# Expert weights of each block: from three VectorE copies to transfers of the sync queue

### What is the reference?

```python
def _L0_ffn_ref(x, ln_g, ln_b, w_r, b_r, W1, b1, W2, b2):
    ...
    logits = jnp.einsum('btd,ed->bte', h, w_r) + b_r
    topk_vals, topk_idx = jax.lax.top_k(logits, K)
    gates = jax.nn.softmax(topk_vals, axis=-1)
    hf = h.reshape(B * T, d)
    hid = jax.nn.gelu(jnp.einsum('nd,edf->nef', hf, W1) + b1, approximate=False)
    expert_stack = jnp.einsum('nef,efd->ned', hid, W2) + b2
    ...
    mixed = jnp.sum(gathered * gates_flat[:, :, None], axis=1).reshape(B, T, d)
    return x + mixed
```

### Which lines change?

The three copies of VectorE and the read of the expert's number there are gone. The sync queue reads the number of the expert and issues three transfers, from the same SBUF tables into buffers in SBUF that now form a ring of four blocks (WR). Weights of block t-4 are issued behind the rows of block t; a buffer is reused once the block four before has gone through Gelu and the addition of b2. TensorE, ScalarE and VectorE wait on the transfers' semaphores instead of on the copies.

```diff
--- before.py
+++ after.py
@@ -75,6 +75,7 @@
 ROWS = 16
 XR = 8
 YR = 8
+WR = 4
 
 
 def attention_and_experts_kernel(nc, x, emb, mask_u, W_DQ, W_UQ, W_QR, W_DKV, W_UK, W_UV, W_KR, W_VR, W_O,
@@ -129,6 +130,7 @@
         s = {name: ctx.enter_context(nc.semaphore(name)) for name in TILE_SEMS + STEP_SEMS + BLOCK_SEMS + OTHER_SEMS}
         row_in = [ctx.enter_context(nc.semaphore(f"row_in{k}")) for k in range(ROWS)]
         xs_in = [ctx.enter_context(nc.semaphore(f"xs_in{k}")) for k in range(XR)]
+        ws_in = [ctx.enter_context(nc.semaphore(f"ws_in{k}")) for k in range(WR)]
         y_out = [ctx.enter_context(nc.semaphore(f"y_out{k}")) for k in range(UNROLL)]
         y12_in = [ctx.enter_context(nc.semaphore(f"y12_in{k}")) for k in range(YR)]
 
@@ -234,9 +236,9 @@
         xs = sb("xs", [P, XR, W])
         y_idx = sb("y_idx", [P, U], U32)
         xsT = sb("xsT_b", [P, 2, P])
-        w1s = sb("w1s", [P, 2, F])
-        b1s = sb("b1s", [P, 2, FC])
-        b2s = sb("b2s", [P, U, D])
+        w1s = sb("w1s", [P, WR, F])
+        b1s = sb("b1s", [P, WR, FC])
+        b2s = sb("b2s", [P, WR, D])
         hid = sb("hid_b", [P, 2, FC, P])
         ysb = sb("ysb", [P, U, D])
         y12 = sb("y12", [P, YR, 2, D])
@@ -478,6 +480,14 @@
                 r = sp.value_load(block_row[0:1, t:t + 1], min_val=0, max_val=E * STRIDE + (SPARE - 1) * P)
                 sp.dma_start(xs[:, t % XR, :], listed_x[bass.ds(r, P), :]).then_inc(xs_in[t % XR], 16)
 
+            def load_weights(t):
+                e = sp.value_load(block_e[0:1, t:t + 1], min_val=0, max_val=E - 1)
+                if t >= WR:
+                    sp.wait_ge(s["hid"], t - WR + 1)
+                    sp.wait_ge(s["y"], t - WR + 1)
+                for to, at, n in ((w1s, w1, F), (b1s, b1c, FC), (b2s, b2_bc, D)):
+                    sp.dma_start(to[:, t % WR, :], at[:, bass.ds(e * n, n)]).then_inc(ws_in[t % WR], 16)
+
             def load_slots(i):
                 if i >= YR:
                     sp.wait_ge(s["mixed"], i - YR + 1)
@@ -494,8 +504,13 @@
 
             sp.wait_ge(s["listed0"], 16 * 2 * CUTS[0])
             sp.wait_ge(s["blocks"], 1)
+            sp.wait_ge(s["w1_in"], 16)
+            sp.wait_ge(s["b2_in"], 16)
+            sp.wait_ge(s["prep_v"], PREP_CENTRE)
             for t in range(NA):
                 load_block(t)
+                if t >= XR - WR:
+                    load_weights(t - (XR - WR))
 
             sp.wait_ge(s["list_ends"], 1)
             for k in range(E):
@@ -516,6 +532,8 @@
                         put(i)
                         if i + YR < CUTS[0]:
                             load_slots(i + YR)
+            for t in range(NB - (XR - WR), NB):
+                load_weights(t)
             for i in range(2 * (NB - SLOTS0 - 2), CUTS[0]):
                 put(i)
                 if i + YR < CUTS[0]:
@@ -685,10 +703,10 @@
                 if within(t, FFN1):
                     n, b = t - FFN1, (u - FFN1) % 2
                     pe.wait_ge(s["xsT"], n + 1)
-                    pe.wait_ge(s["w1_copy"], n + 1)
+                    pe.wait_ge(ws_in[n % WR], 48 * (n // WR + 1))
                     reused(pe, "hid", n)
                     for c in range(FC):
-                        last = pe.matmul(pt[:, b * 512 + c * P:b * 512 + (c + 1) * P], w1s[:, b, c * P:(c + 1) * P],
+                        last = pe.matmul(pt[:, b * 512 + c * P:b * 512 + (c + 1) * P], w1s[:, n % WR, c * P:(c + 1) * P],
                                          xsT[:, b, :], start=True, stop=True)
                     last.then_inc(s["hid_ps"], 1)
                 if within(t, FFN2):
@@ -845,10 +863,11 @@
                 if within(t, FFN1):
                     n, b = t - FFN1, (u - FFN1) % 2
                     act.wait_ge(s["hid_ps"], n + 1)
+                    act.wait_ge(ws_in[n % WR], 48 * (n // WR + 1))
                     reused(act, "y_ps", n)
                     for c in range(FC):
                         last = act.activation(hid[:, b, c, :], pt[:, b * 512 + c * P:b * 512 + (c + 1) * P], ACT.Gelu,
-                                              bias=b1s[:, b, c:c + 1])
+                                              bias=b1s[:, n % WR, c:c + 1])
                     last.then_inc(s["hid"], 1)
 
             for t in range(STEPS_C):
@@ -1282,14 +1301,6 @@
                 dve.tensor_tensor(at, at, xn2[:, b, :], ALU.add).then_inc(s["res"], 1)
 
             def step_c(t, u):
-                if within(t, 0):
-                    b = u % 2
-                    e = dve.value_load(block_e[0:1, bass.ds(t, 1)], min_val=0, max_val=E - 1)
-                    reused(dve, "hid", t)
-                    reused(dve, "y", t, U)
-                    dve.tensor_copy(b2s[:, u % U, :], b2_bc[:, bass.ds(e * D, D)])
-                    dve.tensor_copy(w1s[:, b, :], w1[:, bass.ds(e * F, F)])
-                    dve.tensor_copy(b1s[:, b, :], b1c[:, bass.ds(e * FC, FC)]).then_inc(s["w1_copy"], 1)
                 if within(t, FFN1):
                     n = t - FFN1
                     dve.wait_ge(xs_in[n % XR], turn(n, XR) + 16)
@@ -1301,9 +1312,10 @@
                 if within(t, FFN2):
                     n, b, b4 = t - FFN2, (u - FFN2) % 2, (u - FFN2) % U
                     dve.wait_ge(s["y_ps"], n + 1)
+                    dve.wait_ge(ws_in[n % WR], 48 * (n // WR + 1))
                     if n >= U:
                         dve.wait_ge(y_out[b4], turn(n, U))
-                    dve.tensor_tensor(ysb[:, b4, :], pj[:, b * 512:b * 512 + P], b2s[:, b4, :],
+                    dve.tensor_tensor(ysb[:, b4, :], pj[:, b * 512:b * 512 + P], b2s[:, n % WR, :],
                                       ALU.add).then_inc(s["y"], 1)
 
             for t in range(STEPS_C):
```

### Where does the old version spend its time?

How to read it: one execution, slowest core, us unless ns; L and a number is a source line. 1 busy time by engine, 2 the same in 40 slices (tenths; PEclk the granted TensorE clock), 3 DMA queues, 4 the chain that set the end, 5 groups by cost and what they waited for, 6 DMA issues and landing times. The chain is left out here.

```text
span 556.1 us, 13030 instructions
## 1 busy us (share of the span) xinstructions
PE 420.3 (76%) x2884; PEld 302.2 (54%) x2884; DVE 421.6 (76%) x1830; ACT 366.2 (66%) x1362; POOL 304.3 (55%) x344
## 2 busy tenths in 40 slices
PE   0062798888778788878888787558599999997782
PEld 0041455555444455545554454447589888986772
DVE  1161789899999999999999998646777766567774
ACT  0010698888777787988887787636366666775561
POOL 5777456564676656565655556557644444543342
PEclk9995999999999999999999999958899999999997
DMA  5911000000000000000000002012222222245452
GB/s 138 309 48 42 7 10 7 11 10 7 12 24 17 20 16 17 15 16 16 16 16 12 19 12 54 16 34 73 64 54 64 72 76 78 68 141 157 137 146 86
DMA packets 34556, 29.69 MB, mean 53 GB/s; under 512 B 9336, under 2 KB 29632, under 8 KB 34480
## 3 DMA queue, kind: packets, MB, share of 16 engines
q1 hardware_dynamic: 26784, 17.74, 11.8%
q0 software_dynamic: 6368, 11.04, 6.6%
q10 hardware_dynamic: 1328, 0.06, 0.2%
HBM read 16.81 MB, written 12.01 MB: 52 GB/s over the span
## 5 line engine op out<-in xcount | busy, mean ns | idle before, releaser
L850 ACT ACTIVATE hid_b<-pt,b1s 128x128 f32<-128x128 f32 x284 | 81.0, 368 | 62.4 <-PE pt L691 62.4
L438 POOL DMA_INDIRECT slots_y<-ysb,y_idx x71 | 69.6, 980 | 86.6 <-DVE ysb L1306 84.8
L691 PE MATMUL pt<-xsT_b,w1s 128*128 128x128 f32 x568 | 81.6, 288 | 24.4 <-ACT xsT_b L843 14.3
L691 PEld LDWEIGHTS pt<-xsT_b,w1s 128*128 128x128 f32 x568 | 71.2, 197 | 34.6 <-ACT xsT_b L843 17.9
L699 PE MATMUL pj<-w,hid_b 128*128 x568 | 76.9, 279 | 0.4 <-ACT hid_b L850 0.4
L361 POOL DMA_INDIRECT listed_x<-hn_all,pos_all x64 | 63.6, 994 | 21.1 <-issue 15.8
L699 PEld LDWEIGHTS pj<-w,hid_b 128*128 128x128 f32 x568 | 70.9, 196 | 0.6 <-issue 0.6
L741 ACT ACTIVATE prob<-sc,nmax,norm_w 128x128 f32<-128x128 f32 x128 | 56.9, 463 | 8.0 <-DVE nmax L996 8.0
L600 PE MATMUL pt<-pT_b,vt 128*64 128x512 f32 x128 | 35.4, 625 | 32.3 <-ACT pT_b L825 32.3
L1290 DVE COPY b2s<-b_bc 128x128 f32 x71 | 18.2, 257 | 41.0 <-issue 24.9
L392 POOL TENSOR_TENSOR probn<-prob,linv 128x512 f32<-128x512 f32 x32 | 33.3, 1039 | 25.9 <-DVE linv L1157 25.7
(11 more groups left out here) (226 smaller groups left out, 1140.2 us busy)
## 6 DMA issues: line engine op xcount, KB each, us to landing
xs<-listed_x SPq DMA_DIRECT2D x71, 65.0 KB, 1.9
y<-slots_y SPq DMA_DIRECT2D x32, 128.0 KB, 2.8
w<-in_L_ffn_W SPq DMA_DIRECT2D x1, 2048.0 KB, 10.5
out<-res_all SPq DMA_DIRECT2D x32, 64.0 KB
slots_y<-ysb,y_idx POOLq DMA_INDIRECT x71
listed_x<-hn_all,pos_all POOLq DMA_INDIRECT x64, 2.3
listed_x<-spare SPq DMA_DIRECT2D x15, 65.0 KB
uval_all<-in_L_tok_mask_u,words_T POOLq DMA_INDIRECT x32, 2.4
```

The source lines that it names most:

```text
L438: pool.indirect_dma_start(slots_y, bass.IndirectOffsetOnAxis(ap=y_idx[:, n % U:n % U + 1], axis=0), ysb[:, n % U, :], None).then_inc(y_out ...
L691: last = pe.matmul(pt[:, b * 512 + c * P:b * 512 + (c + 1) * P], w1s[:, b, c * P:(c + 1) * P], xsT[:, b, :], start=True, stop=True)
L850: last = act.activation(hid[:, b, c, :], pt[:, b * 512 + c * P:b * 512 + (c + 1) * P], ACT.Gelu, bias=b1s[:, b, c:c + 1])
```

### What were the times without the change?

| | |
|---|---|
| time, median of 3 runs | 558.1 us (557.1 to 558.63) |
| time of the profiled execution | 557.86 us |
| its span in the profile | 556.1 us |
| mean granted TensorE clock | 0.96 of full speed |
| busy: TensorE matmul | 420.3 us (76%) |
| busy: VectorE | 421.6 us (76%) |
| busy: ScalarE | 366.2 us (66%) |
| busy: GpSimd | 304.3 us (55%) |
| moved by DMA | 29.69 MB, mean 53 GB/s |

### What was predicted before the run?

The sync queue was taken to become the limit: +13, +32, +19 and perhaps 5 us, sum +69 us, with VectorE's saving swallowed. Forecast 622 us, range 590 to 655; slower 0.94.

### Faster or slower?

New time over old: 1.2202, so slower.

| | before | after |
|---|---|---|
| time, median | 557.7 us (557.1 to 558.63, 4 runs) | 679.1 us (678.45 to 685.73, 4 runs) |
| ratio to before | | 1.2202, 95% interval 1.2124 to 1.228 |
| span of the profile | 556.1 us | 677.3 us |
| busy: TensorE matmul | 420.3 us | 447.5 us |
| busy: VectorE | 421.6 us | 378.1 us |

The change makes the kernel 22% slower. VectorE is busy 43.5 us less, as it should be, and the span is 121.2 us longer.

The account below looks back on a forecast made before the run.

Parts of the forecast that it names:

- VectorE paces the mixing stretch, and its relief is worth 8 to 14 us: Mixing blocks: copies and expert read leaving VectorE save about 0.6 us in some 14 blocks, perhaps 0.2 us in earlier ones.
- the work on the sync queue rises by 1.9 us a block: Sync queue, each block: a second value load (about 0.75 us) and three issues (about 0.4 us each) more, 3.0 us in all.
- what that makes by stretches: Expert blocks: queue limits, +13 us over 18 issues, +32 us over 24, +19 us over ten mixing blocks, perhaps 5 us for stops.
- the padding stores and the four last weight loads: Padding stores (8 us) and weight loads after the loop: they now stop TensorE too, perhaps 5 us.
- the spacing of the row loads behind the padding stores: Second stretch, 24 issues in 38.8 us: blocks were taken to pass at 1.7 us each.
- VectorE's saving is swallowed: Whole kernel: the 8 to 14 us saved on VectorE do not show, because VectorE no longer limits.
- the transfers may add queueing: Weight transfers, 322 KB a block: they may add queueing; no size was given.

### Why was the prediction wrong?

The direction was right, and so was the main mechanism; the size was not: 622 us (590 to 655) was forecast, 679.1 us was measured, +121 us against a forecast +64.

**The main cause.** The sync queue issues its transfers one after the other, and each weight transfer takes 0.64 us of it (0.50 for the issue, 0.14 for address work), whatever it carries. Three of them, a value load of 0.76 us (the read of the expert's number) and the row load with its own value load make 3.7 us a block, where TensorE had needed about 2.1 us for one (2.7 in the mixing stretch, the last part of the kernel, in which output tiles are mixed too). From block 8 on the queue has no lead left, and TensorE waits for weights: in most blocks it starts about 1.9 us after the block's last transfer was issued. Shown by runs: the same 322 KB in one transfer took 607.8 us, three transfers with a quarter of W1 took 682.6 us, three full ones 679.1 us. So the number of issues sets the time and the bytes do not. Seven buffers instead of four took 675.8 us, so the depth of the ring does not set it either; with four the queue waited for a free buffer 4.3 us in all.

**Step: VectorE paces the mixing stretch, and its relief is worth 8 to 14 us.** Right in kind, too small. With neither copies nor transfers the kernel took 539.6 us against 557.8, a gain of 18.2 us. That VectorE's copies were what the matmuls waited for is shown by the same run: without them the idle time ahead of the matmuls (0.59 us) is gone. The profile had named ScalarE's xsT_b as the end of that wait, but the matmuls need the xsT_b of one step earlier, and without the copies they start (494.87 us) before that instruction does (495.08 us). The step looked mainly at the mixing stretch. But the first loads for mixing came 11.2 us earlier too (479.43 against 490.67 us): nearly two thirds of the gain lies ahead of that stretch, where most blocks took 2.07 to 2.25 us and fall to about 1.9 us. Within it the gain is held down by the queue: even without weight loads it issues only one row load in 3.1 us there, and TensorE comes to wait for rows. The prediction knew of these 3.1 us, but did not count them against the relief.

**Step: the work on the sync queue rises by 1.9 us a block.** This is the step that failed. It took 0.4 us for each issue with its address work, from the row load's 0.33 us. Measured: 0.64 us each, so 1.93 us for three instead of 1.2. The value load had been put at 0.75 us and takes 0.76 us. The block takes 3.7 us instead of 3.0, and 5.8 instead of 5.0 where output tiles are loaded and stored as well. An issue from a table in SBUF at an address from a register to a ring in SBUF was not in the trace of the kernel before, and the shortest row at hand was taken for it. Its other issues were not all that short: stores and loads of output tiles took 0.43 us each there. The runs show that size is not what makes an issue dearer; what does stays open.

**Step: what that makes by stretches.** Forecast were +13 us ahead of the padding stores, +32 us from there to mixing, +19 us in mixing, and 5 us for the padding stores and the four last weight loads; measured +31, +51, +32 and +7 us. Two things were short. The first is the price of a block. It was 3.76 us on average instead of 3.0 over the 18 blocks ahead of the padding stores (403.78 to 471.52 us) and the 24 behind them, and 5.6 instead of 5.0 over ten of mixing (580.30 to 636.20 us): 14, 18 and 5 us. The second is the number of blocks. Nothing was put down for the seven blocks from 8 to 14, after which the kernel was already 4 us behind (the row load of block 15 at 403.78 us instead of 400.03), nor for four of the 14 blocks from the first loads for mixing on, which brought 7 to 8 us. Together that is about 49 of the 52 us that the stretches were too low. The forecast of the whole was lower still than the sum of its own terms, 622 against 558 + 69 = 627 us, for no reason that a row gave.

It also read the spacing of the row loads behind the padding stores, 1.7 us, as the pace at which blocks pass. The row loads were catching up there; TensorE went from block 33 (456.54 us) to block 52 (495.24 us) at 2.04 us each. The sum is not hurt, since it was made between marks of the queue. And the padding stores cost nothing of their own: TensorE did stop for them, 11.7 us once, but the queue takes 10 to 11 us there with and without the change.

**Step: VectorE's saving is swallowed.** Right. In the profile after, VectorE is busy 43.5 us less and idle most of the time in the expert blocks; it cannot shorten a stretch that the sync queue limits. The 18 us come back only in the run that loads no weights.

**Step: the transfers may add queueing.** It was left out of the sum, rightly. The DMA engines' mean busy share in the mixing stretch is 0.44 (the window below), and the run with 14 MB less was no faster. The Trainium skill, page "DMA: Bandwidth & Descriptors", section "Issuing engines are not separate DMA queues", states that initiating transfers from several engines saves only the time that the sequencer takes to initiate them, usually small beside the transfer itself. This case agrees that the time at stake is the sequencer's. One issue of 0.50 us is indeed shorter than a transfer (1.9 us from issue to landing for a row load), but the transfers of a block overlap (all three are issued within 1.8 us) and their issues do not: 3 x 0.64 us a block on one queue cost more than all that VectorE gave back.

**What stays open.** Whether the same transfers would pay from two queues, or with the expert's number loaded once for several blocks, was not tried. With one transfer a block the kernel is still 50 us slower than with the copies (607.8 against 557.8), and the queue still takes 2.5 us a block at least. It also waited 13.8 us in seven waits for a free buffer in that run, so a deeper ring might pay there; that was not tried.

### What carries over to other kernels?

Before moving small copies onto a DMA queue, add up what each block costs that queue in issues and value loads, from rows of its own timeline, and compare the sum with the time of a block. Three copies that took VectorE 0.64 us of a block, 1.1 us with the read of the expert's number, became 2.7 us of the sync queue, its read included. Count every block from the point at which the queue has no lead left, and look at what the queue does already: here it had 3.1 us of work for each block of the mixing stretch, hidden only by its lead. Take the price of an issue from the same kind of transfer, and if there is none in the trace, from the dearest kind that is. If data must move by DMA, lay tables out so that one transfer takes all: two issues fewer gave back 71 us here.

### What did the runs show of the hardware?

An issue between two SBUF tiles took 0.50 us for 2 KB, for 64 KB, for 256 KB and for 322 KB: on this queue an issue of this kind has a price of its own that the size does not change.

TensorE's granted clock fell to its lower level (1.2 GHz, 0.50 of full speed) after it had stood idle, and came back. Four windows of the kernel after, and one over the mixing stretch (us, busy us of each engine, granted clock, DMA share, GB/s):

```profile
566.00:578.00 12.00, 5.81 (x48) 5.16 (x47) 3.18 (x13) 4.47 (x15) 2.90 (x3) 1.00 0.56 177
579.00:585.00 6.00, 3.97 (x17) 3.59 (x17) 0.28 (x2) 1.20 (x5) 0.00 (x0) 0.50 0.40 125
586.00:592.00 6.00, 2.71 (x23) 2.50 (x24) 2.09 (x8) 1.49 (x5) 1.23 (x2) 1.00 0.53 161
593.00:612.00 19.00, 12.67 (x57) 11.55 (x56) 4.95 (x18) 5.56 (x19) 2.90 (x3) 0.50 0.47 142
580.00:640.00 60.00, 36.54 (x187) 32.95 (x187) 15.67 (x58) 17.25 (x55) 10.55 (x11) 0.67 0.44 134
```

Two groups of eight matmuls of the same line in this kernel's timeline, with the idle time ahead of them:

```profile
561.68 1.13 PE L709 MATMUL pt<-xsT_b,w1s 128*128 128x128 f32 x8 [0.29 <-issue]
...
580.93 2.05 PE L709 MATMUL pt<-xsT_b,w1s 128*128 128x128 f32 x8 [5.59 <-issue]
```

The clock was still full while TensorE stood idle for 1.6 to 1.9 us ahead of each group (565 to 574 us); it was down in the window that begins at the end of an idle time of 5.59 us, in which the queue issued the eight first loads for mixing. A group takes 2.05 us at the lower level instead of 1.13. TensorE's busy time rose by 27 us for the same work, and the two lines of the expert matmuls rose by 30 us (from 158.5 to 188.2). Little of it should be on the path, since the sync queue has 5.8 us of work a block in the mixing stretch (all its waits for the mixed tiles come to 5.3 us in ten), but no run took it apart.
